# One block from projection to experts: routing between the shared expert's steps, norm centered on ScalarE, scaled and shifted on GpSimd

## Chip, cores and metric

One core of a Trainium2 chip runs the whole program. The metric is device time in microseconds (us) of one launch, smaller is better. Engines: TensorE (PE) multiplies, VectorE (DVE), ScalarE (ACT) and GpSimd (POOL) work on tiles of 128 partitions, SyncE (SP) mostly issues DMAs. Each engine runs its own list of instructions in order; they meet at semaphores.

## What is computed

Two adaptive layer-norm blocks in a row on x of 4 x 512 tokens with 512 features. The change lies in the first one:

```python
mod = silu(c) @ wmod                 # six rows of 512 per batch and layer (shifts, scales, gates)
x = x + gate_a * (ctx @ Wproj.T + bproj)          # ctx: 16-head attention
h = layernorm(x) * (1 + scale_b) + shift_b        # eps 1e-5
probs = softmax(h @ gate_w)          # 8 experts, top 2, capacity 320 per expert and choice
out = sum over the 2 choices: prob * (expert_e(h) + branch_e(h))   # dropped beyond capacity
out = out + 0.2 * (shared(h) + shared_branch(h))
# expert: gelu(h @ w1 + b1) @ w2 + b2, hidden size 2048; branch: gelu(h @ wd) @ wu, rank 32
```

Everything is float32; the large products are made of three products of a high and a low part each. The second block (another attention, a router over eight smaller experts) is left as it is, but for its six modulation rows.

## The kernel before

The program is a row of blocks with a barrier between two: `project_qkv` (norm, q, k, v of four batches), `attention0`, `project_and_norm0`, `route` (layer 0), `experts0`, then the second layer. B is 4 batches, TB is 4 tiles of 128 tokens a batch, NT is 16 tiles, KC is 4 chunks of 128 features.

`project_qkv` works batch by batch. PE makes q and k for four groups of heads, turns the next batch's normed x in between, then makes v. The products of the modulation rows of layer 0 (`Modulation.multiply`) follow after batch 0; DVE finishes the rows (`finish`) in batch 1, SP stores them. Layer 1's six rows are made in `route`.

`project_and_norm0` loops over batches. PE projects a batch ahead (`project`), DVE adds the bias (L952), POOL multiplies by the gate (L781), DVE adds to x (`NormPass.add`, L789), takes statistics, ACT the root (L801), DVE centers (L809), POOL scales (L816), DVE shifts (L822), SP stores h (L908), PE turns h (L860) and multiplies with the router's weights (`RouterPass.tensor`, L851), ACT takes both out (L873, L875). h and the gate's and scale's tiles have one buffer each, so their loads (`load_gate`, `load_mod`) wait for the batch before.

`route` is one long line of small DVE operations from logits to rows of the dispatch buffer, with an Exp on ACT and two counting products on PE in it; behind the latter PE makes layer 1's modulation rows.

`experts0` runs twelve passes v: four of the shared expert (one batch each, h read back from `h_rows0`) and eight experts. A pass turns x (`turn`), makes the narrow branch (`hidden(0, None, ...)`), then 16 steps: `hidden(a)` makes chunk a of the hidden layer, ACT takes Gelu, DVE splits it; `output(a - 1)` adds a chunk to the result. DVE splits the first weight, ACT and POOL the second (high part L1499, low part L1368). SP loads weights four chunks at a time and, in pass 0, also h for the scatter into the dispatch buffer, whose DMAs POOL issues between its splits.

## Time and profile before

| | |
|---|---|
| median of three runs | 2712.43 us (2709.84 to 2712.99) |
| the profiled execution | 2711.42 us, span 2709.8 us, mean granted PE clock 0.912 |
| PE busy | 2274.1 us, 84% of the span |
| DVE, ACT, POOL busy | 1195.3, 740.0, 740.1 us |
| DMA | 337.70 MB, mean 125 GB/s |

A row of the timeline gives start, length, engine, line, operation, output<-inputs and, in brackets, how long the engine sat idle before it and what ended that. A window row gives each engine's busy time with the number of instructions, the granted clock of PE (1.00 is 2.4 GHz, 0.50 is 1.2 GHz), and the busy share and rate of the DMA engines. "SPq" is a DMA issued by SP.

### The profile page before, as it was taken

The numbers are of one execution on the slowest core, as the hardware profiler recorded it, in microseconds if no ns is written. First come the engines' busy times: TensorE is split into PE (matmuls) and PEld (weight loads), VectorE is DVE, ScalarE is ACT, GpSimd is POOL, SyncE is SP. The second block draws the span as 40 slices with busy tenths as digits, with TensorE's granted clock in tenths as the row PEclk, the third lists the DMA queues.
The fourth block names the chain that finished last, engine by engine and source line by source line (L and its number), as shares of the span: only waits on it lengthen the run. The fifth ranks groups of instructions, "written<-read, shape, count | busy, mean of one in ns | idle before, by whom it ended". The sixth has DMA issues, their size and how long they took to land. (4 is left out here: it accounts for less than half of the span.)

```text
span 2709.8 us, 31077 instructions
## 1 busy us (share of the span) xinstructions
PE 2274.1 (84%) x10163; PEld 1636.1 (60%) x10164; DVE 1195.3 (44%) x1894; ACT 740.0 (27%) x1270; POOL 740.1 (27%) x617
## 2 busy tenths in 40 slices
PE   6976888795899999999999999999756770899980
PEld 4662333253678778989878898887524440566640
DVE  3324777576443444333445434344257752111114
ACT  4223555411222223222222322222222220121211
POOL 0002666542432222111122211121244414000016
PEclk9987999996899999999999999999877775999995
DMA  6347666123741333121322313212242216421115
GB/s 248 140 144 198 184 184 197 40 74 142 276 176 77 135 131 126 67 104 62 135 110 86 135 53 143 104 62 115 101 161 86 85 43 250 165 70 62 66 59 189
DMA packets 105526, 337.70 MB, mean 125 GB/s; under 512 B 10320, under 2 KB 10704, under 8 KB 89232
## 3 DMA queue, kind: packets, MB, share of 16 engines
q1 hardware_dynamic: 79216, 253.31, 27.8%
q0 software_dynamic: 18736, 64.50, 6.4%
q10 hardware_dynamic: 7504, 19.01, 1.8%
q8 instruction: 37, 0.61, 0.1%
q14 instruction: 33, 0.27, 0.0%
HBM read 240.62 MB, written 96.03 MB: 124 GB/s over the span
## 5 line engine op out<-in xcount | busy, mean ns | idle before, releaser
L1368 POOL TENSOR_TENSOR e_w_lo<-e_w_raw,e_w_hi 128x512 fp32r<-128x512 f32 x192 | 257.9, 1343 | 951.3 <-ACT e_w_hi L1499 951.3
L1401 PE MATMUL e_h<-e_x_hi,e_w_hi 128*128 128x512 f32 (+1 forms) x1024 | 361.3, 353 | 13.4 <-ACT e_branch_g_raw L1491 11.6
L1403 PE MATMUL e_h<-e_x_hi,e_w_lo 128*128 128x512 f32 (+1 forms) x1024 | 359.5, 351 | 0.0
L1402 PE MATMUL e_h<-e_x_lo,e_w_hi 128*128 128x512 f32 (+1 forms) x1024 | 359.2, 351 | 0.0
L1593 DVE CAST e_g_hi<-e_g_raw 128x640 fp32r<-128x640 f32 (+1 forms) x192 | 91.1, 474 | 606.6 <-ACT e_g_raw L1491 606.0
L1438 PE MATMUL e_y<-e_w_hi,e_g_hi 128*128 128x512 f32 x832 | 329.1, 396 | 0.0
L1439 PE MATMUL e_y<-e_w_lo,e_g_hi 128*128 128x512 f32 x832 | 324.7, 390 | 0.0
L1440 PE MATMUL e_y<-e_w_hi,e_g_lo 128*128 128x512 f32 x832 | 324.4, 390 | 0.0
L1491 ACT ACTIVATE e_g_raw<-e_h,e_b_sb 128x512 f32<-128x512 f32 (+1 forms) x256 | 155.9, 609 | 444.2 <-PE e_h L1403 437.9
L1499 ACT ACTIVATE e_w_hi<-e_w_raw 128x512 fp32r<-128x512 f32 x192 | 121.4, 632 | 381.8 <-PE e_y L1440 376.5
L1401 PEld LDWEIGHTS e_h<-e_x_hi,e_w_hi 128*128 128x128 f32 x1024 | 193.1, 189 | 43.1 <-ACT e_branch_g_raw L1491 11.2
L559 POOL TENSOR_TENSOR a_prob_sums<-a_prob 128x512 f32<-128x512 f32 x128 | 167.6, 1326 | 146.8 <-ACT a_prob L687 144.8
L1402 PEld LDWEIGHTS e_h<-e_x_lo,e_w_hi 128*128 128x128 f32 x1024 | 193.4, 189 | 22.1
L1403 PEld LDWEIGHTS e_h<-e_x_hi,e_w_lo 128*128 128x128 f32 x1024 | 193.3, 189 | 20.7
L714 DVE TENSOR_REDUCE a_max<-a_scores 128x2 f32<-128x1024 f32 x128 | 153.8, 1222 | 108.3 <-PE a_scores L578 108.3
L2022 PE MATMUL e_gu_psum<-e_wgu,e_xt 128*128 x624 | 199.8, 464 | 0.9 <-ACT e_xt L2072 0.9
L1440 PEld LDWEIGHTS e_y<-e_w_hi,e_g_lo 128*128 128x128 f32 x832 | 156.2, 188 | 33.4
L687 ACT ACTIVATE a_prob<-a_scores_t 128x512 f32<-128x512 f32 x256 | 144.4, 596 | 115.7 <-PE a_scores_t L593 109.0
L1438 PEld LDWEIGHTS e_y<-e_w_hi,e_g_hi 128*128 128x128 f32 x832 | 156.3, 188 | 29.3
L1439 PEld LDWEIGHTS e_y<-e_w_lo,e_g_hi 128*128 128x128 f32 x832 | 156.4, 188 | 28.5
L2022 PEld LDWEIGHTS e_gu_psum<-e_wgu,e_xt 128*128 128x128 f32 x624 | 116.3, 192 | 69.9 <-issue 20.6
L1595 DVE TENSOR_TENSOR e_g_lo<-e_g_raw,e_g_hi 128x640 fp32r<-128x640 f32 (+1 forms) x192 | 150.0, 781 | 6.6
(229 smaller groups left out, 3210.6 us busy)
## 6 DMA issues: line engine op xcount, KB each, us to landing
e_w_raw<-in_w SPq DMA_DIRECT2D x96, 1024.0 KB, 6.8
dispatch<-zero_rows POOLq DMA_DIRECT2D x19, 1024.0 KB, 9.6
qk_parts<-a_parts SPq DMA_DIRECT2D x16, 1024.0 KB, 4.3
a_stacks<-qk_parts SPq DMA_DIRECT2D x32, 512.0 KB, 7.9
wmod_sb<-in_wmod SPq DMA_DIRECT2D x12, 1024.0 KB, 11.9
e_x_raw<-dispatch SPq DMA_DIRECT2D x8, 1280.0 KB, 8.4
expert_out<-e_y_sb ACTq DMA_DIRECT2D x8, 1280.0 KB, 8.5
e_x<-dispatch SPq DMA_DIRECT2D x39, 256.0 KB, 2.6
```

What stands on the lines that cost most here:

```text
L559: pool.tensor_tensor(sums[:, p, a, :], prob[:, 2 * p, a, :], prob[:, 2 * p + 1, a, :], ALU.add).then_inc(summed, 1)
L714: dve.tensor_reduce(mx[:, 2 * s:2 * s + 2], sc[:, n % 2, :, :], AX.X, ALU.max).then_inc(max_done, 1)
L1368: pool.tensor_tensor(w2l[:, c % 2, :], w2_raw[:, c // GROUP % 2, c % GROUP, :], w2h[:, c % 2, :].bitcast(F32), ALU.subtract).then_inc(w2_s ...
L1401: pe.matmul(out, wh[:, c, :], xh[:, c, rows], start=(c == 0), stop=False)
L1402: pe.matmul(out, wh[:, c, :], xl[:, c, rows], start=False, stop=False)
L1403: mm = pe.matmul(out, wl[:, c, :], xh[:, c, rows], start=False, stop=(c == KC - 1))
L1438: pe.matmul(y[:, t, :], sh, wh, start=False, stop=False)
L1439: pe.matmul(y[:, t, :], sh, wl, start=False, stop=False)
L1440: mm = pe.matmul(y[:, t, :], sl, wh, start=False, stop=last)
L1491: act.activation(dst[:, rows], hb[0:width, i, 0:n], ACT.Gelu, bias=bias).then_inc(gelu_done, 2 // len(parts))
L1595: dve.tensor_tensor(lo, raw, hi.bitcast(F32), ALU.subtract).then_inc(g_split, 1)
L2022: mm = pe.matmul(pgu[:, 2 * p + which, 0:INNER], xt[:, p, c, :], w, start=(c == 0), stop=(c == KC - 1))
```

## The change

`project_and_norm0`, `route` for layer 0 and `experts0` become one block, `project_and_experts0`. All twelve modulation rows are made in `project_qkv` (groups 1 and 2 after batch 0, 3 and 4 after batch 1, 5 after batch 2). The norm's centering moves from DVE to ACT with two columns that DVE makes (`columns`, `center_by_columns`); POOL does scale and shift (`scale_and_shift`). PE projects ten tiles, then router 0, four tiles, router 1, two tiles; routers 2 and 3 and the counting products run inside the shared expert's pass 0. The steps of the routing stand between the DVE steps of passes 0 (`chances`, `choices`) and 1 (`rows`), the scatters are issued in pass 2. The first two groups of the shared expert's weights are loaded ahead of the projection. x's tile, the result's tile, the scatter ring and the routing tables lie in the memory of `ctx_t`. Passes 1 and 2 are written out on SP, POOL and DVE; they stay a loop on PE and ACT. Two more sets of semaphores are retired. The core of the diff:

```diff
-        mods = Modulation(k, st, 0, ((SA, CA), (GA, SB_), (CB, GB)), 4)
+        mods = Modulation(k, st, [[(layer, n) for n in pair] for layer in range(2)
+                                  for pair in ((SA, CA), (GA, SB_), (CB, GB))], 4)
...
-                        if b == 1 and j == 2:
-                            mods.store(sp, 1)
-                            mods.store(sp, 2)
+                        if b > 0 and j == 2:
+                            for g in MOD_GROUPS[b - 1]:
+                                mods.store(sp, g)
...
+                    if b + 1 < B - 1:
+                        for g in MOD_GROUPS[b + 1]:
+                            mods.load_w(sp, g)
...
-                        mods.multiply(pe, 1)
-                        mods.multiply(pe, 2)
+                    if b < B - 1:
+                        for g in MOD_GROUPS[b]:
+                            mods.multiply(pe, g)
...
-                        if b == 1 and j == 0:
-                            mods.finish(dve, 1)
-                            mods.finish(dve, 2)
+                        if b > 0 and j == 0:
+                            for g in MOD_GROUPS[b - 1]:
+                                if g > Modulation.BANKS:
+                                    mods.wait_stored(dve, g - Modulation.BANKS)
+                                mods.finish(dve, g)
...
+    def columns(self, dve, b):
+
+        dve.wait_ge(self.sd_done, self.before + b + 1)
+        dve.wait_ge(self.centered, self.count(b))
+        dve.reciprocal(self.rstd[:, :], self.sd[:, :]).then_inc(self.rstd_done, 1)
+        dve.wait_ge(self.rstd_done, self.before + b + 1)
+        dve.scalar_tensor_tensor(out=self.bias[:, :], in0=self.mean_var[:, :, 0], scalar=-1.0, in1=self.rstd[:, :],
+                                 op0=ALU.mult, op1=ALU.mult).then_inc(self.bias_done, 1)
+
+    def center_by_columns(self, act, b):
+        act.wait_ge(self.bias_done, b + 1)
+        for i in range(TB):
+            act.activation(self.h[:, i, :], tile_of(self.k.x, b * TB + i), ACT.Identity, scale=self.rstd[:, i:i + 1],
+                           bias=self.bias[:, i:i + 1]).then_inc(self.centered, 1)
...
+    def scale_and_shift(self, pool, b):
+        self.wait_mod(pool, b)
+        for i in range(TB):
+            pool.wait_ge(self.centered, self.count(b, i + 1))
+            pool.tensor_tensor(self.h[:, i, :], self.h[:, i, :], self.mod[:, 1, :], ALU.mult).then_inc(self.scaled, 1)
+            pool.wait_ge(self.scaled, self.count(b, i + 1))
+            pool.tensor_tensor(self.h[:, i, :], self.h[:, i, :], self.mod[:, 2, :], ALU.add).then_inc(self.h_ready, 1)
...
+        late = ctx_t.rearrange("p j b s -> p (j b) s")
+        scatter = Scatter(k, st, 0, h_rows, routing, k.dispatch, ring=late[:, 10:14, :])
         assert NT == FC
-        x_raw = sb("x_raw", [P, 5, D])
+        wproj, bias = sb("wproj", [P, KC, D]), sb("bproj", [P, D])
+        x_raw, y_sb = late[:, 0:5, :], late[:, 5:10, :]
...
+                        if not (isinstance(v, int) and v == 0 and g < 2):
+                            done = FC * v + (GROUP * (g - 1) if g >= 2 else 0)
+                            sp.wait_ge(w1_split, done)
+                            sp.wait_ge(w2_split, done)
+                            load_weights(w, g)
...
+                        if isinstance(v, int) and v == 2:
 
                             for t in range(GROUP * g, GROUP * (g + 1)):
                                 scatter.load(sp, t)
...
+                sp.dma_start(wproj[:, :, :], ins["wproj"]).then_inc(proj_loaded, 16)
+                sp.dma_start(bias[:, :], ins["bproj"].broadcast_to([P, D])).then_inc(proj_loaded, 16)
+                norm.load_gate(sp, 0)
+                norm.load_mod(sp, 0)
+                router.load(sp)
+                sp.dma_start(wd_raw[:, :, :], ins["wd"]).then_inc(small_loaded, 16)
+                sp.dma_start(b1[:, :], ins["b1"]).then_inc(small_loaded, 16)
+                load_branch(0)
+                load_weights(0, 0)
+                load_weights(0, 1)
+                for b in range(B):
+                    if b + 1 < B:
+                        norm.load_gate(sp, b + 1)
+                    for i in range(TB):
+                        sp.wait_ge(norm.h_ready, norm.count(b, i + 1))
+                        sp.dma_start(h_rows(b, i), norm.h[:, i, :]).then_inc(stored, 16)
+                    if b + 1 < B:
+                        norm.load_mod(sp, b + 1)
+                    if b == 0:
+                        sp.wait_ge(stored, 16 * TB)
+                        load_x(0, 4)
+                sp.wait_ge(stored, 16 * NT)
+                loops(sp, body, written_out=True)
...
+                        if isinstance(v, int) and v == 0 and c == 1:
+                            norm.scale_and_shift(pool, B - 1)
+                        if isinstance(v, int) and v == 2:
+                            pool.wait_ge(rows_done, 1)
                             scatter.scatter(pool, c)
...
+                for b in range(B):
+                    norm.gate(pool, b)
+                    if b > 0:
+                        norm.scale_and_shift(pool, b - 1)
+                loops(pool, body, written_out=True)
...
+                            router.tensor(pe, 2)
+                            for a in range(2, STEPS - 1):
+                                hidden(a, a % 2, used)
+                                output(a - 1, (a - 1) % 2, used)
+                                if a == 5:
+                                    router.tensor(pe, 3)
+                            count()
+                            return last_steps(used)
...
+                for n in range(10):
+                    project(n // TB, n % TB)
+                router.tensor(pe, 0)
+                for n in range(10, 14):
+                    project(n // TB, n % TB)
+                router.tensor(pe, 1)
+                for n in range(14, NT):
+                    project(n // TB, n % TB)
                 for c in range(KC):
                     turn(0, 4, c, first=True)
...
+                def center(b):
+                    act.wait_ge(router.t_full, router.count(b))
+                    act.wait_ge(stored, 16 * TB * b)
+                    norm.center_by_columns(act, b)
...
+                                if c == 0:
+                                    router.scalar(act, 2)
+                                    center(B - 1)
+                                if c == 4:
+                                    router.scalar(act, 3)
+                                if c == 7:
+                                    act.wait_ge(exp_in, 1)
+                                    act.activation(logits[:, :, :], logits[:, :, :], ACT.Exp).then_inc(exp_out, 1)
...
+                for b in range(2):
+                    norm.root(act, b)
+                    center(b)
+                    router.scalar(act, b)
+                norm.root(act, 2)
+                center(2)
                 take_x(0, 4)
+                norm.root(act, 3)
                 loops(act, body)
...
+                def project(b, tiles):
+                    for i in tiles:
+                        dve.wait_ge(proj_full, TB * b + i + 1)
+                        dve.tensor_tensor(norm.delta[:, i, :], y[:, i, :], bias[:, :], ALU.add
+                                          ).then_inc(norm.delta_ready, 1)
...
+                def beside(v, a):
+
+                    if v == 0 and a == 7:
+                        chances()
+                    if v == 0 and 9 <= a <= 14:
+                        next(chosen, None)
+                    if v == 1 and 1 <= a <= 12:
+                        next(placed, None)
...
+                dve.wait_ge(proj_loaded, 32)
+                project(0, range(TB))
+                for b in range(B):
+                    norm.add(dve, b)
+                    norm.statistics(dve, b)
+                    if b + 1 < B:
+                        project(b + 1, range(0, 2))
+                    norm.columns(dve, b)
+                    if b + 1 < B:
+                        project(b + 1, range(2, TB))
+                    if b == 2:
+                        split_branch(0, 0)
+                        split_x(0, 4)
+                loops(dve, body, written_out=True)
...
         project_qkv(k)
-        k.retire("q_", "mod0_", "ln1_")
+        k.retire("q_", "mod_", "ln1_")
         k.x = k.sb("x_resid", [P, NT, D])
         with ExitStack() as ctx_stack:
             ctx_t = k.sb("ctx_t", [P, QUADS, B, S], stack=ctx_stack)
-            if phases >= 1:
-                attention0(k, ctx_t)
-            if phases >= 2:
-                project_and_norm0(k, ctx_t, logits, h_rows0)
-        if phases >= 2:
-            route(k, "rt0", 0, logits, routing)
-        if phases >= 3:
-            experts0(k, routing, scatter(0, k.dispatch))
+            attention0(k, ctx_t)
+            k.retire("a0_", "x_", "zero_")
+            project_and_experts0(k, ctx_t, logits, routing)
+        k.retire("p_", "rt0_", "r0_", "e0_")
```

## Rows read from the trace of the kernel before

**Rows 1.** Windows by stage: each engine's busy us (instructions), PE clock, DMA share, GB/s.
```profile
538.00:644.00 106.00, 87.08 (x320) 52.28 (x320) 74.82 (x100) 16.38 (x29) 46.64 (x32) 0.82 0.29 82
...
644.00:674.30 30.30, 11.88 (x52) 2.97 (x52) 20.45 (x93) 3.04 (x4) 1.50 (x8) 0.61 0.52 211
...
674.30:701.80 27.50, 14.57 (x44) 9.16 (x45) 9.82 (x18) 5.46 (x8) 6.08 (x5) 0.57 0.94 346
...
701.80:1947.00 1245.20, 1221.97 (x6045) 1034.86 (x6044) 539.19 (x893) 342.09 (x573) 284.25 (x219) 1.00 0.29 109
```

**Rows 2.** Timeline (start, us, engine, line) from projection to the shared expert.
```profile
543.82 29.59 PE L928 MATMUL proj_psum<-wproj_sb,ctx_t 128*128 128x512 f32 x64 [11.03 <-DMA bproj_tile<-in_bproj]
...
682.41 1.97 PE L1394 MATMUL e_h<-ident,e_x_raw 128*128 128x128 f32 x8 [14.60 <-DMA e_x_raw<-h_rows]
...
688.95 0.64 PE L1401 MATMUL e_h<-e_x_hi,e_wd_hi 128*32 128x512 f32 x1 [1.41 <-DVE e_x_lo L1566]
...
694.47 1.28 ACT L1491 ACT_TABLE_LOAD   x1 [6.29 <-PE e_h L1403]
...
696.49 0.47 PE L1401 MATMUL e_h<-e_x_hi,e_w_hi 128*128 128x512 f32 x1 [2.21 <-ACT e_branch_g_raw L1491]
```

**Rows 3.** Timeline of the first stage: modulation products, statistics, transposes of x.
```profile
49.20 1.95 PE L356 MATMUL a_gen<-ident,ln_x 128*128 128x128 f32 x8 [2.28 <-ACT ln_x L293]
...
69.41 7.04 PE L150 MATMUL mod_psum<-wmod_sb,c_t_silu 128*4 128x512 f32 x32
...
91.23 2.46 DVE L416 BATCH_NORM_STATS2 ln_stats<-ln_x 128x6 f32<-128x512 f32 x4
...
97.72 1.97 PE L356 MATMUL a_gen<-ident,ln_x 128*128 128x128 f32 x8 [4.59 <-ACT ln_x L293]
```

**Rows 4.** Timeline where the first stage ends and the attention begins.
```profile
190.99 0.33 SPq L278 DMA_DIRECT2D v_rows<-a_v_out  x1
...
196.16 5.21 POOL L547 MEMSET a_stacks<- 1x6144 f32 x1 [162.11 <-POOLq L95]
```

**Rows 5.** Timeline of TensorE: four projection tiles each, after router 0 and 1.
```profile
579.63 13.98 PE L928 MATMUL proj_psum<-wproj_sb,ctx_t 128*128 128x512 f32 x32
...
600.00 16.77 PE L928 MATMUL proj_psum<-wproj_sb,ctx_t 128*128 128x512 f32 x32
```

**Rows 6.** Timeline: the root of batch 0.
```profile
567.05 0.30 ACT L801 ACTIVATE n_sd<-n_mean_var,eps 128x4 f32<-128x4 f32 x1 [27.72 <-DVE n_mean_var L797]
```

**Rows 7.** Timeline of the first stage: ScalarE centers a batch.
```profile
10.33 2.93 ACT L293 ACTIVATE ln_x<-ln_x,ln_shift,ln_rstd 128x512 f32<-128x512 f32 x4 [0.44 <-DVE ln_shift L424]
```

**Rows 8.** Tile views, min/median/max ns: operations; then landing of gates, of h stores.
```profile
L781 POOL TENSOR_TENSOR n_delta<-n_delta,n_mod x16: 1263/1279/1722, 550.2 to 620.3; 128x512 f32<-128x512 f32 x16
...
L816 POOL TENSOR_TENSOR n_h<-n_h,n_mod x16: 1426/1443/1717, 568.3 to 631.8; 128x512 f32<-128x512 f32 x16
...
DMA to landing us min/median/max: 3.1/4.9/7.8
...
DMA to landing us min/median/max: 2.1/2.1/2.3
```

**Rows 9.** Timeline of router 0: first and last transposes, logits taken.
```profile
573.25 0.60 PE L860 MATMUL r_t_psum<-ident,n_h 128*128 128x128 f32 x4
...
577.41 0.63 PE L860 MATMUL r_t_psum<-ident,n_h 128*128 128x128 f32 x4
...
579.91 0.18 ACT L875 COPY logits<-r_l_psum 128x32 f32 x1 [1.24 <-PE r_l_psum L851]
```

**Rows 10.** Timeline: two steps' first matmuls; the page's costliest groups: DVE, idle us.
```profile
772.58 0.39 PE L1401 MATMUL e_h<-e_x_hi,e_w_hi 128*128 128x512 f32 x1
...
778.02 0.39 PE L1401 MATMUL e_h<-e_x_hi,e_w_hi 128*128 128x512 f32 x1
...
L1593 DVE CAST e_g_hi<-e_g_raw 128x640 fp32r<-128x640 f32 (+1 forms) x192 | 91.1, 474 | 606.6 <-ACT e_g_raw L1491 606.0
```

**Rows 11.** Windows, columns as in the first group: batch 3's router.
```profile
634.00:640.00 6.00, 5.83 (x29) 5.86 (x30) 1.27 (x3) 1.38 (x3) 0.00 (x0) 0.50 0.35 131
```

More of the change, by code:

```diff
@@ L130, in load_c, with place, slot, rows_to @@
+    def place(self, buf, row):
+        first, g = self.spot[row]
+        return buf[first:first + B, g % self.BANKS, :]
+    def slot(self, row):
+        return self.order.index(row) % self.slots
+    def rows_to(self, g):
+        return sum(len(group) for group in self.groups[:g + 1])
     def load_c(self, eng):
-        eng.dma_start(self.c_t[:, :, :], self.k.ins["c_t"][:, self.layer]).then_inc(self.c_loaded, 16)
+        eng.dma_start(self.c_t[:, :, :, :], self.k.ins["c_t"]).then_inc(self.c_loaded, 16)
@@ L825, with __init__ @@
 class RouterPass:
-    def __init__(self, k, st, name, w_name, norm, logits, before=0):
+    def __init__(self, k, st, name, w_name, norm, logits, before=0, banks=None):
         self.k, self.norm, self.logits, self.w_name, self.before = k, norm, logits, w_name, before
@@ L1006, in wait_done, with route1 @@
             eng.wait_ge(s, 16 * 2 * self.uses(NT))
-def route(k, name, layer, logits, routing, make_scatter=None, tile_expert=None, weights=None):
+def route1(k, logits, routing, make_scatter, tile_expert, weights):
+    name, layer = "rt1", 1
     nc = k.nc
@@ L1062, in _ @@
             def _(sp):
-                if layer == 0:
-                    mods.load_c(sp)
-                    for g in range(2):
-                        mods.load_w(sp, g)
-                    for g in range(2):
-                        mods.store(sp, g)
-                    mods.wait_stored(sp)
-                else:
-                    for t in range(NT):
-                        scatter.load(sp, t)
+                for t in range(NT):
+                    scatter.load(sp, t)
             @block.gpsimd
@@ L1109, in _ @@
                           stop=True).then_inc(counted, 1)
-                if layer == 0:
-                    for g in range(2):
-                        mods.multiply(pe, g)
             @block.vector
@@ L1186, in _ @@
+                step(dve.tensor_tensor(cmp[:, :, :], tiles, starts, ALU.is_ge))
+                step(dve.tensor_reduce(te[:, :], cmp[:, :, :], AX.X, ALU.add))
+                step(dve.tensor_scalar(tile_expert[:, 0, :], te[:, :], -1.0, None, ALU.add))
+                step(dve.tensor_scalar(tile_expert[:, 1, :], te[:, :], float(weights.FIRST + 1),
+                                       float(weights.all_loaded),
+                                       ALU.is_ge, ALU.mult))
                 step(dve.tensor_tensor(ket(prod), ket(onehot),
@@ L1380, in turn @@
                         pe.wait_ge(x_loaded, 16 * v + 16)
+                        if first:
+                            pe.wait_ge(router.t_taken, 2 * TB)
                     elif c in (None, 1):
@@ new lines, in step, with over_e, ket, line @@
+                def step(ins):
+                    routing.steps += 1
+                    ins.then_inc(step_done, 1)
+                    dve.wait_ge(step_done, routing.steps)
+                def over_e(ap):
+                    return ap.rearrange("p (t a) -> p t a", a=1).broadcast_to([P, NT, E])
+                def ket(ap):
+                    return ap.rearrange("p k e t -> p (k e) t")
+                def line(ap):
+                    return ap.rearrange("p k e t -> p (k e t)")
+                top, total_p, inv = (stat[:, n, :] for n in range(3))
```

423 lines of the change are left out of this document (219 added, 204 removed).

## Prediction

> **What bounds the kernel now.** I read the windows by stage first [rows 1]. From 701.8 to 1947 us the experts keep TensorE (PE) busy 1222 of 1245 us at full clock, so nothing that other engines do there can gain much. Ahead of them lie three stages that are chains of waits: the projection with norm and router (538 to 644 us; PE 82% busy, clock 0.82), the routing with the second layer's modulation rows (644 to 674 us; PE 12 of 30 us) and the start of the experts (674 to 702 us, clock 0.57, DMA 0.94 busy with weights that were not asked for earlier). I take them as one path, from the first projection matmul at 543.8 us to the first full step of the shared expert, the hidden layer's chunk that starts at 696.5 us [rows 2]. The change competes for these 152.7 us. I measure it at that matmul, then add what it puts into the expert steps behind it, and what it adds before.
>
> **The change, part by part.** All times are those of the profiled execution, in the clock of before.
>
> *Modulation of layer 1.* It leaves the routing stage, where its cost is part of the path above, and comes into the first stage as three more groups. There two groups took PE from 69.4 to 76.4 us, back to back with the projections on both sides [rows 3]: 3.5 us a group, three groups 10.5 us. Nothing hides this; PE works without a gap there but for the wait on the centered x. That wait was 2.3 us for batch 1 and 4.6 us for batch 2, where VectorE (DVE) first worked off two groups of rows [rows 3]. Batch 3 now gets such rows ahead of it too, fewer (seven DVE operations against ten); some 0.6 us, between 0 and 2.3. SyncE (SP) is moved past a queue here: 4 MB of weights, and waits for two products of PE, now stand ahead of the load of batch 2's x. SP gets past at about 77.5 us; 5 MB from 73 us at the 346 GB/s of [rows 1] have landed at 88.5 us, and DVE wants x at 91.2 us [rows 3]. Cover 2.7 us; if the stores take bandwidth, up to 3 us are lost. I take none. Sum: +11.1 us.
>
> *Two more retirements of semaphores*, one behind the attention and one behind the experts. Before shows one: from the issue of the last v store to the next block's memset lie 5.2 us [rows 4], in which a 1 MB store lands. So between 0 and 5.2 us each, nearer to the lower end; I take 0.6 each, +1.2 us.
>
> *The projection, new order.* PE no longer waits for the norm before each batch: ten tiles, router 0, four tiles, router 1, two tiles. Eight tiles took 29.6 us from 543.8 us (first at half clock) [rows 2], one tile at full clock 3.5 us [rows 5]; so tile 9 ends at 580.4 us. Batch 0's root is at 567.1 us as before [rows 6]; with two projections taken in between, the two columns are ready at 568.8 us, and ScalarE (ACT) centers in 2.9 us (the same form took that in the first stage [rows 7]), till 571.7. What paces from here is GpSimd (POOL). Its multiply takes 1.28 us alone and 1.43 us beside DVE work [rows 8]. Before it had eight a batch (gate and scale); now it has twelve, since the shift comes from DVE, and each shift waits for its own scale. The wait between two dependent POOL operations isn't shown for this form; I take 0.07 us, so one batch's scale and shift cost 8 x 1.35 = 10.8 us (12.0 at 1.43).
>
> Step by step: the gate of batch 1 waits for tile 7 (573.4 us), is done at 575.4; scale and shift of batch 0 to 586.2. Router 0 ends 2.4 us after its last tile of h (last transposes to logits took 2.7 us [rows 9]), 588.6. Then SP decides: it stores h (landing 2.1 us [rows 8]), waits for that, loads batch 0's x for the expert, and only then the gate of batch 2, which lands 4.9 us after issue [rows 8] (3.1 to 7.8), at 594.4. POOL waits there, since its queue has gate 2 ahead of scale 1. Gate 599.5, scale and shift of batch 1 to 610.3, router 1 to 613.5 (half a us of doubt on either side for the clock). PE's tiles 10 to 13 are done by 605 and lie beside this. Tiles 14 and 15 take 7.0 us at full clock; after a pause four tiles took 16.8 instead of 14.0 us [rows 5], so up to 2.8 more, I take 1.4: 621.9. Turning x for the expert took 6.5 us (682.4 to 688.95 [rows 2]): 628.4. DVE stands in its queue behind this with batch 3's add (2.8 to 5.4 us, the latter beside POOL, I take 4.0), statistics and columns (91.2 to 97.7 us less 2.9 of centering = 3.6 [rows 3, 7]); ACT takes batch 3's root before the expert's first Gelu, and PE's narrow branch is hidden in that. 636.0. From the Gelu table's load to the first full step 2.0 us [rows 2]: 638.0 us against 696.5. Gain 58.5 us.
>
> *Inside the shared expert's first pass.* PE now runs there what stood ahead: router 2 and router 3, 6.7 us each at full clock (573.25 to 579.9 [rows 9]); the counting products, two of half a projection matmul's width (14.0/16 = 0.87 us [rows 5]), 0.9 us. GpSimd's scale and shift of batch 3 stands in its queue ahead of the low half of chunk 1's second weight: after router 2, ACT centers (first tile 0.8 us), POOL needs 10.8 us and 1.3 for the weight, 12.9 us in all; PE has one and a half steps of 5.44 us [rows 10], 8.2 us, before it needs that weight: it waits 4.7 us (0 to 6). Three pauses (two routers, this wait) can each be followed by half clock: 0 to 2.8 us each [rows 5], I take 1.5. The routing's vector steps are spread over the steps of passes 0 and 1, where DVE has 3.2 us idle a step (606.6 us before 192 instructions [rows 10]); no piece there is longer than that, so I cost them at nothing. Uncovered, they are the 20 us that DVE was busy in the routing stage [rows 1], modulation included. The Exp in their midst costs ACT two table loads of 1.3 us [rows 2], inside a step. Scatters move from pass 0 to pass 2 with the same queue around them, nothing. Sum: 6.7 + 6.7 + 0.9 + 4.7 + 4.5 = 23.5 us given back.
>
> **A rule against it.** POOL's scale took 1.43 us beside DVE's operations and its gate 1.28 us at the median [rows 8]. The Trainium skill, "GPSIMD Engine Reference", section "1. Specifications", says GpSimd shares its SBUF interfaces with VectorE and contends with DVE instructions that have two SBUF inputs; DVE's residual adds are such and now lie beside scale and shift. By that rule three passes of 12.0 instead of 10.8 us count, and the time would be 2692 us, inside the forecast's band; the trace agrees as far as the 1.43 goes.
>
> **The sum.** 2711.4 us (the profiled execution, span 2709.8; the median of the three is 2712.4, 0.04% more, and I leave that aside) + 11.1 + 1.2 - 58.5 + 23.5 = 2688.7 us, say 2689.
>
> **Rivals.**
> 1. *The pauses cost nothing.* Router and waits end before the clock falls, and the weight on GpSimd is covered by a late step: -4.5, -4.7 and -1.4 us, 2678 us. For it: router 0 of before was followed by four tiles at full clock [rows 5]. Against it: router 1 was not.
> 2. *The clock stays at half* from router 1 until the wait for the weight is over. Before, batch 3's router ran at 0.50 [rows 11]. Tiles 14 and 15 then take 14 us (+5.6), the routers double (+13.4), router 1's end +2.4: 2710 us, no change.
> 3. *The pair on GpSimd is slow.* Each shift waits for its scale through a semaphore, and POOL's queue is the pace in batches 0, 1 and 3: 24 operations lie on the path. Each us more per operation costs 24 us; at 2.5 us an operation instead of 1.35 the time is 2716 us, slower. It decides from 2.3 us (2711.4 reached). Against it: the longest such operation of before is 1.72 us [rows 8], which gives 2698.
> 4. *The routing isn't hidden*: DVE's pieces push its weight splits behind PE's need, and it does not do what it says. With 16 us of it on PE's path 2705 us. Against it 3.2 us of idle a step.
>
> **How the numbers follow.** Forecast (2681 to 2698) 0.60; rival 1 (2671 to 2681) 0.14; rival 2 and mixtures on its side (2698 to 2712) 0.17; rival 4 0.05; rival 3 0.04. Bounds of the terms: all low, 2676; all high (scale and shift 12.0, gate load 7.8, late x, full half-clock price), 2704. The range 2676 to 2704 leaves out the far end of rival 1, half of rival 2 and rival 3, about 2 in 10. A measurement of this kernel tells about 0.2%, 5.4 us, from no change: faster (below 2707) 0.91, same 0.05, slower 0.04.
>
> **What would show it.** In the profile of after: the first stage's PE longer by 10 to 13 us; tile 9's end near 580 plus that shift; GpSimd with hardly an idle us between 575 and 633 (shifted) but for one wait of some 8 us on a gate load; the first full step some 94 us behind the first projection matmul instead of 152.7; in the first pass two router blocks of 6 to 9 us and one PE wait of 3 to 6 us on the second weight's low half; DVE's routing without a PE wait behind it. I am wrong if the wait on GpSimd is longer than the routers together, if x of batch 2 comes late, or if the clock of the stretch from router 1 on lies near 0.5.

## The result, and the profile after

The changed kernel takes 2699.8 us in the median of eleven runs (2694.8 to 2706.9), the kernel before 2710.3 us beside it (2706.8 to 2713.0): ratio 0.9961, 95% interval 0.995 to 0.9972, 10.5 us less. The forecast was 2689 us, 23 us less. The direction holds and the time lies in the range, but less than half of the gain came. The profiled execution of after took 2705.2 us, span 2703.4.

The timeline of after answers to [rows 2, 4 and 5]: the last v store, ten, four and two projection tiles, the second half of turning x, the first full step, and the copy of the first pass's result.

```profile
204.25 0.35 SPq L289 DMA_DIRECT2D v_rows<-a_v_out  x1
...
559.69 36.48 PE L1478 MATMUL e_y<-e_wproj,ctx_t 128*128 128x512 f32 x80 [11.34 <-DMA e_bproj<-in_bproj]
607.50 15.86 PE L1478 MATMUL e_y<-e_wproj,ctx_t 128*128 128x512 f32 x32
635.71 8.54 PE L1478 MATMUL e_y<-e_wproj,ctx_t 128*128 128x512 f32 x16
...
649.17 1.97 PE L1382 MATMUL e_h<-ident,ctx_t 128*128 128x128 f32 x8 [4.04 <-DVE e_x_lo L1615]
664.45 0.76 PE L1389 MATMUL e_h<-e_x_hi,e_w_hi 128*128 128x512 f32 x1 [7.54 <-ACT e_branch_g_raw L1525]
...
780.05 2.06 ACT L1568 COPY ctx_t<-e_y 128x512 f32<-128x512 f32 x4
```

The windows by stage (columns as in [rows 1]): projection to the last tile, turning x to the first full step, the first pass.

```profile
554.00:644.00 90.00, 77.84 (x224) 43.13 (x225) 36.39 (x59) 15.82 (x26) 43.57 (x38) 0.83 0.46 136
644.00:664.40 20.40, 7.46 (x29) 4.05 (x27) 17.44 (x26) 4.54 (x8) 13.01 (x9) 0.70 0.27 77
664.40:780.00 115.60, 110.97 (x504) 91.89 (x504) 53.72 (x130) 33.59 (x53) 33.69 (x24) 0.92 0.22 83
```

In the second window PE works 7.5 of 20.4 us while DVE is busy for 17.4 and POOL for 13.0. The timelines of these two carry most of what follows. First GpSimd: scale and shift of batch 0 (first and last row), the gate of batch 2, scale of batch 1, the slowest scale of batch 2.

```profile
591.72 1.72 POOL L855 TENSOR_TENSOR n_h<-n_h,n_mod 128x512 f32<-128x512 f32 x1
...
602.00 1.26 POOL L857 TENSOR_TENSOR n_h<-n_h,n_mod 128x512 f32<-128x512 f32 x1
614.59 5.39 POOL L799 TENSOR_TENSOR n_delta<-n_delta,n_mod 128x512 f32<-128x512 f32 x4 [11.32 <-DMA n_mod<-mod_rows]
619.94 1.71 POOL L855 TENSOR_TENSOR n_h<-n_h,n_mod 128x512 f32<-128x512 f32 x1
...
654.98 1.74 POOL L855 TENSOR_TENSOR n_h<-n_h,n_mod 128x512 f32<-128x512 f32 x1
```

SyncE issued the load for which that gate waited behind the 1 MB load of x:

```profile
605.30 0.38 SPq L1270 DMA_DIRECT2D ctx_t<-h_rows  x1
605.74 0.49 SPq L780 DMA_DIRECT2D n_mod<-mod_rows  x1
```

Then VectorE: statistics of batch 2, the branch's last split, two splits of x, batch 3's adds, a copy of a weight with GpSimd idle and one beside the pair of batch 3.

```profile
624.02 2.47 DVE L812 BATCH_NORM_STATS2 n_stats<-x_resid 128x6 f32<-128x512 f32 x4
...
646.75 1.64 DVE L1602 TENSOR_TENSOR e_wu_b_stack<-e_wu_b_raw,e_wu_b_stack 33x512 fp32r<-33x512 f32 x1
648.42 1.29 DVE L1615 TENSOR_TENSOR e_x_lo<-e_h,e_x_hi 128x512 fp32r<-128x512 f32 x2
...
652.41 6.52 DVE L807 TENSOR_TENSOR x_resid<-x_resid,n_delta 128x512 f32<-128x512 f32 x4
...
662.74 0.43 DVE L1630 CAST e_w_hi<-e_w_raw 128x512 fp32r<-128x512 f32 x1
...
684.55 1.51 DVE L1630 CAST e_w_hi<-e_w_raw 128x512 fp32r<-128x512 f32 x1
```

The same marks in two executions of before and in seven of after (the kernel itself twice, and five experiments below that leave most stretches alone: gate2_ahead, x1_early, no_retires, mods_twice, tiles12) give this ledger, in us; means of after omit a run that changes the stretch (gate2_ahead and tiles12 edit the chain and did not move it; without them its mean is 105.6):

| stretch | before | after, mean (range) | forecast | measured |
|---|---|---|---|---|
| start to last v store | 191.0, 192.4 | 203.5 (202.1 to 204.5) | +11.1 | +11.8 |
| v store to first load of the attention | 5.2, 5.2 | 5.6 | 0 | +0.4 |
| attention, with the added retirement behind it | 341.7, 343.2 | 339.9 (338.1 to 344.3) | +0.6 | -2.5 |
| first projection matmul to first full step ("the chain") | 152.7, 154.3 | 105.7 (104.8 to 106.3) | -58.5 | -47.8 |
| first full step to the first pass's copy | 91.8, 92.0 | 116.0 (115.6 to 116.4) | +23.5 | +24.1 |
| on to the last store of the experts | 1158.9, 1155.2 | 1159.7 (1157.6 to 1163.7) | 0 | +2.6 |
| that store to the first load of the combine | 5.5, 5.5 | 6.8 | +0.6 | +1.3 |

The measured column adds up to -10.1 us. Not in it are the 5.5 to 5.9 us from the first load of the projection to its first matmul, and the second layer (757.2 and 757.6 us before, 753.3 to 759.1 in these executions of after). The attention runs the same instructions as before, and its difference lies within what one kernel shows from execution to execution. Of the later passes, 1 and 2 now carry the rows of the routing and the scatters as well: from copy to copy they take 95.05 and 94.95 us in after, 95.06 and 95.00 in before; where the +2.6 us of the whole stretch lie stays open. Of the other stretches all but one came out within 1 us. The chain alone is short by 10.7 us.

The median of before beside the experiments lay between 2709.3 and 2712.1 us, so times of different experiments compare to 2 or 3 us only; the readings below go by the stretches first.

### The profile page after: what moved, and what is told of

Same layout as the page of the kernel before. It is cut to its first block and busy times, and to the rows that moved or that the text cites. A ratio compares the mean times of both kernels' runs of the same rounds, so it can differ in the third digit from the quotient of the medians.

```text
span 2703.4 us, 30798 instructions
## 1 busy us (share of the span) xinstructions
PE 2286.6 (85%) x10163; PEld 1642.8 (61%) x10164; DVE 1173.9 (43%) x1866; ACT 747.2 (28%) x1282; POOL 761.4 (28%) x632
## 5 line engine op out<-in xcount | busy, mean ns | idle before, releaser
L1389 PE MATMUL e_h<-e_x_hi,e_w_hi 128*128 128x512 f32 (+1 forms) x1024 | 364.0, 355 | 19.6 <-ACT e_branch_g_raw L1525 17.4
L1389 PEld LDWEIGHTS e_h<-e_x_hi,e_w_hi 128*128 128x128 f32 x1024 | 194.4, 190 | 49.2 <-ACT e_branch_g_raw L1525 11.8
```

The source lines that it names most:

```text
L1389: pe.matmul(out, wh[:, c, :], xh[:, c, rows], start=(c == 0), stop=False)
```

## The experiments

**The terms outside the chain.** Both kernels once more without an edit; the layer-1 products twice (first edit); no added retirements (the other two):

```diff
-        for c in range(KC):
+        for c in list(range(KC)) * (2 if g >= self.BANKS else 1):
...
-            k.retire("a0_", "x_", "zero_")
...
-        k.retire("p_", "rt0_", "r0_", "e0_")
```

> The changed kernel as it is, a second profiled execution of it. The eleven times of the first measurement lie between 2694.8 and 2706.9 us (median 2699.8), those of the kernel before between 2706.8 and 2713.0. If the missing gain comes from fixed waits (the gate load of batch 2 behind the load of x, VectorE's adds beside GpSimd's pair), the same steps show the same lengths here: first projection matmul to first full step 103 to 106 us, first full step to the shared expert's first store 115 to 117 us. If it comes from pieces at half clock that fall differently from execution to execution, these two lengths differ from 104.8 and 115.6 us by 3 us or more, as the time does.

Measured: 2699.1 us, ratio 0.9961 (0.9946 to 0.9976); chain 106.2, first pass 116.0. The steps repeat. What differs between the two profiled executions is the attention, 344.3 and 338.8 us: the first one was 5.5 us above its median, and the attention's instructions are those of before.

> The kernel before, a second profiled execution. In the changed kernel's the attention took 337.5 to 344.3 us and the first stage ended at 202.2 to 204.8 us, for the same instructions; the kernel before has shown one value of each, 341.7 and 191.0. If these spreads are of every execution, the attention lies between 337 and 345 us here too, and the first stage ends between 189 and 193 us; the chain from the first projection matmul to the first full step is within 2 us of 152.7 and the first pass within 1 us of 91.8.

Measured: 2712.5 us; attention 343.2, chain 154.3, first pass 92.0, and the last v store, in SyncE's timeline, at 192.4:

```profile
192.42 0.33 SPq L278 DMA_DIRECT2D v_rows<-a_v_out  x1
```

> PE computes the three groups of layer 1's modulation rows in the first stage twice, with the same result. Theory (nothing hides them, 3.5 us a group): the last v store of the first stage comes 10 to 11 us later, at 212.5 to 215.5 us (202.2 to 204.8 in the eight profiled executions with them once). Rival (a part is hidden by the waits for the centered x, or the loads of their weights are what paces): under 8 us later.

Measured: the last v store moves to 215.1, 11.6 us behind the mean (SyncE's timeline):

```profile
215.05 0.36 SPq L289 DMA_DIRECT2D v_rows<-a_v_out  x1
```

Nothing hides these products, as forecast; a group costs some 3.9 us rather than 3.5.

> The two added retirements of semaphores, behind the attention and behind the experts, are left out. From the last store of the experts to the first load of the combine 6.8 us passed in every execution of the changed kernel, 5.5 before. Theory (the difference is the retirement's price, and the one behind the attention costs the same): that stretch is 5.4 to 5.6 us again, and the kernel 1.5 to 2.7 us faster. Rival (the store itself lands later than before): it stays at 6.8 us.

Measured: the stretch is 5.46 us again (1937.75 to 1943.21), so the retirement behind the experts costs 1.3 us. The one behind the attention can be read between its last row and the next block's first load: 0.98 us in after, 0.29 without the retirement, here and in before. It costs 0.7 us, so the two together 2.0 us where 1.2 were forecast, and not the same price each as the theory had it. The time, 2703.9 us in one run, tells nothing of so small a difference. The two ends of the stretch behind the experts, in the timelines of ScalarE's queue and of SyncE:

```profile
1937.75 0.39 ACTq L1571 DMA_DIRECT2D expert_out<-ctx_t  x1
```
```profile
1943.21 0.38 SPq L1790 DMA_DIRECT2D c_shared_rows<-shared_out  x1
```

Those behind the attention, in the timelines of VectorE and SyncE, first after, then before:

```profile
552.48 0.69 DVE L740 TENSOR_TENSOR ctx_t<-a_ctx_raw,a_rec 128x512 f32<-128x512 f32 x1
```
```profile
554.15 0.36 SPq L1300 DMA_DIRECT2D e_wproj<-in_wproj  x1
```
```profile
536.91 0.69 DVE L723 TENSOR_TENSOR ctx_t<-a_ctx_raw,a_rec 128x512 f32<-128x512 f32 x1
```
```profile
537.89 0.36 SPq L897 DMA_DIRECT2D wproj_sb<-in_wproj  x1
```

**VectorE beside GpSimd.** The pair of batch 2 (its scale and shift) waits for batch 3's adds:

```diff
                     if b > 0:
+                        if b == B - 1:
+                            pool.wait_ge(norm.added, NT)
                         norm.scale_and_shift(pool, b - 1)
```

> GpSimd's scale and shift of batch 2 waits until VectorE has added batch 3's rows, and so no longer runs beside the split of the branch (1.23 and 1.64 us for operations that took 0.29 and 0.69 us in the first pass) and the four adds (6.52 us). Theory (the two engines slow each other where both work on SBUF): the two splits take 1.0 instead of 2.9 us, the adds 2.8 to 4 us instead of 6.5, so the first full step comes 4 to 5 us earlier; the pair then lies beside the first splits of the expert, which costs 1 to 3 us of it: 2696 to 2698 us. Rival (the adds are slow for their own sake, or wait for their operands): they stay at 6 us or more, and the first full step moves by under 1 us.

Measured: 2694.5 us, ratio 0.995 (0.9935 to 0.9964); chain 99.4, first pass 116.4. Its DVE timeline, the same two operations as above, then a weight split that the moved pair now meets:

```profile
637.44 0.69 DVE L1604 TENSOR_TENSOR e_wu_b_stack<-e_wu_b_raw,e_wu_b_stack 33x512 fp32r<-33x512 f32 x1
...
641.89 2.48 DVE L807 TENSOR_TENSOR x_resid<-x_resid,n_delta 128x512 f32<-128x512 f32 x4
...
648.69 1.64 DVE L1634 TENSOR_TENSOR e_w_lo<-e_w_raw,e_w_hi 128x512 fp32r<-128x512 f32 x1
```

The adds fall from 6.5 to 2.5 us, the split from 1.64 to 0.69, and the slow operation is now the one beside the pair. The theory holds and was priced too low: the chain gains 6.3 us. The branch's first split stays at 1.23 us: it still runs beside the last gate row of batch 3.

**The gate of batch 2**, for which GpSimd waits 11.3 us. Its load ahead of the load of x:

```diff
-                    if b + 1 < B:
+                    if b + 1 < B and b != 1:
                         norm.load_gate(sp, b + 1)
...
+                        norm.load_gate(sp, 2)
                         sp.wait_ge(stored, 16 * TB)
                         load_x(0, 4)
```

> SyncE issues the gate of batch 2 ahead of its wait for batch 0's four h stores and of the 1 MB load of x, not behind them. Theory (this load is on the path; it landed 11.3 us after the last shift of batch 0, forecast 8.2): GpSimd's wait of 11.3 us ends when the delta rows of tiles 10 and 11 are there, since PE runs those two tiles behind router 0; that is some 2.5 to 3 us earlier, and the first full step with it: 2697 us. Rival (the gate of batch 2 has other cover: its delta rows come just as late): under 0.7 us, 2699 to 2700 us.

Measured: 2700.7 us, ratio 0.9964 (0.995 to 0.9978), chain 106.0: the theory falls. The timelines of SyncE, with the load, and of POOL tell why:

```profile
600.28 0.43 SPq L780 DMA_DIRECT2D n_mod<-mod_rows  x1
```

```profile
607.45 3.84 POOL L799 TENSOR_TENSOR n_delta<-n_delta,n_mod 128x512 f32<-128x512 f32 x3 [8.53 <-DMA n_mod<-mod_rows]
613.46 1.64 POOL L799 TENSOR_TENSOR n_delta<-n_delta,n_mod 128x512 f32<-128x512 f32 x1 [2.17 <-DVE n_delta L1657]
```

Counted from the first projection matmul the gate starts 1.8 us earlier than in after and 2.6 earlier than in after_again; then its last row waits for tile 11, and it ends where it ended (60.8 us after that matmul, 60.3 in after).

The pair of batch 1 ahead of that gate in GpSimd's queue:

```diff
+                    if b == 2:
+                        norm.scale_and_shift(pool, 1)
                     norm.gate(pool, b)
-                    if b > 0:
+                    if b in (1, 3):
                         norm.scale_and_shift(pool, b - 1)
```

> GpSimd takes scale and shift of batch 1 ahead of the gate of batch 2 instead of behind it. The gate's load issued earlier moved nothing (the wait shrank from 11.1 to 8.5 us, and then the last gate row waited 2.2 us for PE's tile 11), so GpSimd idles 9 to 11 us there for one of two things. Theory (its queue order is the price: batch 1 is centered by about 49 us after the first projection matmul, but stands behind a gate that cannot start before 55 us): scale and shift of batch 1 end some 8 to 10 us earlier, router 1 too, and the chain from the first projection matmul to the first full step falls from 105.5 us to 95 to 98 us: 2690 to 2693 us. Rival (the gate, moved behind, now ends later and holds batch 2's adds, so that tiles 14 and 15 and the turn wait for VectorE): the chain stays above 102 us, 2697 to 2700 us.

Measured: 2696.7 us, ratio 0.9931 (0.9914 to 0.9948), chain 98.6, a little short of the theory's 95 to 98; the time misses the theory's 2690 to 2693, in six runs from 2686 to 2701. GpSimd's idle time there is on the path.

Two more tiles ahead of router 0:

```diff
-                for n in range(10):
+                for n in range(12):
                     project(n // TB, n % TB)
                 router.tensor(pe, 0)
-                for n in range(10, 14):
+                for n in range(12, 14):
```

> PE computes tiles 10 and 11 ahead of router 0 instead of behind it; nothing else. Theory (gate load and tile 11 are two covers of the same wait): GpSimd still waits for the gate's load, which lands 55 us after the first projection matmul as before, the last gate row waits no more, and the chain to the first full step stays at 104 to 106 us (105.4 in the mean of eight executions). Rival (tile 11 alone is the price): the chain falls by 3 us or more.

Measured: 2700.3 us, ratio 0.9962 (0.9946 to 0.9978), chain 106.3. So there are two covers, waits that hide each other, and taking away the other one alone shows nothing either; GpSimd's timeline:

```profile
608.94 5.82 POOL L799 TENSOR_TENSOR n_delta<-n_delta,n_mod 128x512 f32<-128x512 f32 x4 [11.28 <-DMA n_mod<-mod_rows]
```

That edit, and the gate's load ahead of the h stores:

```diff
-                    if b + 1 < B:
-                        norm.load_gate(sp, b + 1)
+                    if b == 0:
+                        norm.load_gate(sp, 1)
+                        norm.load_gate(sp, 2)
+                    if b == 2:
+                        norm.load_gate(sp, 3)
                     for i in range(TB):
                         sp.wait_ge(norm.h_ready, norm.count(b, i + 1))
```

> The same, and the gate of batch 2 loaded ahead of batch 0's h stores, as soon as the gate of batch 1 is used. Theory (both covers gone): GpSimd works off the gate of batch 2 right behind the pair of batch 0, by 50 to 51 us after the first projection matmul instead of 61, its pair of batch 1 follows by 62 to 63 instead of 72.6, and the chain falls by 8 to 11 us, to 94 to 97 us: 2688 to 2691 us. Rival (batch 1's centered rows or batch 2's adds come due next, since ScalarE centers batch 1 only behind router 0 and the stores): 3 us or less.

Measured: 2694.8 us, ratio 0.9944 (0.9928 to 0.9959), chain 98.9. Both covers gone, the gate runs in two pieces in GpSimd's timeline:

```profile
597.72 2.50 POOL L799 TENSOR_TENSOR n_delta<-n_delta,n_mod 128x512 f32<-128x512 f32 x2
605.22 2.94 POOL L799 TENSOR_TENSOR n_delta<-n_delta,n_mod 128x512 f32<-128x512 f32 x2 [5.01 <-DVE n_delta L1659]
```

It is done 54.1 us after the first matmul (608.2 less 554.0) instead of 60.3 (620.0 less 559.7). The gain, 6.8 us, is smaller than expected because a third wait comes forward: the deltas of tiles 10 and 11 stand on VectorE behind the columns of batch 1, which need ScalarE's root behind router 0.

**Both together**, the edits of tiles12_gate and of pair2_late:

> The changed kernel with tiles 10 and 11 ahead of router 0, the gate of batch 2 loaded early, and the pair of batch 2 behind batch 3's adds; the pairs stay on GpSimd. Each alone brought the chain from 105.4 to 98.9 and to 99.4 us. Theory (two separate prices that make up what the forecast missed): 92 to 94 us, at the 94.2 us that were forecast, and 2687 to 2689 us. Rival (one price seen twice): 97 us or more, 2691 us or more.

Measured: 2688.2 us, ratio 0.9908 (0.9889 to 0.9926). The chain is 94.6 us, from 552.92 to 647.47, where 94.2 was forecast; the adds are short. From its timelines, the first projection matmul, the adds and the first full step:

```profile
552.92 7.53 PE L1483 MATMUL e_y<-e_wproj,ctx_t 128*128 128x512 f32 x13 [11.45 <-DMA e_bproj<-in_bproj]
```
```profile
638.97 2.49 DVE L807 TENSOR_TENSOR x_resid<-x_resid,n_delta 128x512 f32<-128x512 f32 x4
```
```profile
647.47 0.50 PE L1394 MATMUL e_h<-e_x_hi,e_w_hi 128*128 128x512 f32 x1 [3.03 <-DVE e_w_lo L1637]
```

6.3 and 6.8 us alone, 11.1 together: two nearly separate prices, and together about what the forecast of the chain missed. The first pass is 113.5 us here instead of 116.0, at a granted clock of 0.94 instead of 0.92; neither edit aimed at that.

**The first pass's wait of 4.1 us.** In pair3_spread GpSimd takes batch 3 a tile a chunk (first edit), in x1_early SyncE loads x and branch of the second pass ahead of batch 3's stores (the other two), in spread_x1 both hold:

```diff
-                        if isinstance(v, int) and v == 0 and c == 1:
-                            norm.scale_and_shift(pool, B - 1)
+                        if isinstance(v, int) and v == 0 and 1 <= c <= TB:
+                            norm.scale_and_shift(pool, B - 1, [c - 1])
...
-                        if g == 1 and after:
+                        if g == 1 and after and not (isinstance(v, int) and v == 0):
...
+                    if b == B - 1:
+                        sp.wait_ge(xt_split, 4)
+                        sp.wait_ge(branch_split, 2)
+                        sp.wait_ge(stored, 16 * 3 * TB)
+                        load_x(1, 4)
+                        load_branch(0)
```

> GpSimd takes scale and shift of batch 3 one tile at a time, behind the low halves of the second weights of chunks 0 to 3, instead of all four tiles ahead of chunk 1's. A tile needs 2.9 us and a low half 1.3, together less than a step of 5.44 us. Theory (PE's wait of 4.1 us is for that low half, and the half clock behind it costs more): the wait goes, and the first pass shortens by 4 to 6 us: 2694 to 2696 us. Rival (VectorE's splits of the hidden layer, which took 9.3 us for six operations beside the pair, are what comes last there): the wait turns into waits for VectorE of together 2 us or more, and the pass shortens by under 2.5 us.

> SyncE loads x and branch of the second pass ahead of batch 3's four h stores, not behind them. VectorE waited 6.2 us for that branch in the first pass, and it ended no wait of PE. Theory (that wait is hidden by PE's wait of 4.1 us for GpSimd's low half): no change, 2698.5 to 2700 us, PE's wait of 4.1 us stays. Rival (VectorE's wait holds PE as well): the first pass falls by 2 us or more from 115.9 us.

> Both: scale and shift of batch 3 one tile a chunk, and x and branch of the second pass loaded ahead of batch 3's stores. The first alone made the pass 4 us longer: PE's wait of 4.1 us went, but one of 10.7 us for VectorE's weight split came, which stood behind a branch load that SyncE issues behind batch 3's stores. Theory (the two waits covered each other; with both causes gone PE waits for neither): the first pass falls from 115.9 to 110 to 112 us, 2693.5 to 2696 us. Rival (something else comes due, VectorE slowed by GpSimd's pair above all): waits of 3 us or more remain, 2697 us or more.

Measured: pair3_spread 2707.2 us, ratio 0.9992 (0.9981 to 1.0003), first pass 119.9; x1_early 2698.1 us, 0.9948 (0.9933 to 0.9963), 116.1; spread_x1 2696.8 us, 0.9932 (0.9915 to 0.9949), 109.8. PE's waits in the pass, in this order (total, times, longest us): first after, then pair3_spread, x1_early and spread_x1.

```profile
PE e_y L1428 <- POOL e_w_lo L1340: 4.1, 1, 4.1
```
```profile
PE e_h L1389 <- DVE e_w_lo L1632: 10.7, 1, 10.7
```
```profile
PE e_y L1434 <- POOL e_w_lo L1346: 4.1, 1, 4.1
```
```profile
PE e_h L1395 <- DVE e_w_lo L1638: 1.3, 1, 1.3
```

What held VectorE in pair3_spread, from its timeline:

```profile
699.19 0.23 DVE L1597 CAST e_wd_hi<-e_wd_raw 128x128 fp32r<-128x128 f32 x1 [12.36 <-DMA e_wu_b_raw<-in_wu_b]
```

Taking the wait away alone made the pass 4 us longer, since SyncE loads the next pass's branch only behind batch 3's stores and VectorE's queue holds the weight splits behind that branch; loading it early alone changed nothing; both together gave 6.2 us. Of the 7.4 us by which pair3_spread's median lies above after's, 4 lie in the first pass; where the rest lies stays open.

**Half of the change undone, and a better version.** Shifts of batches 0 and 1 on VectorE, GpSimd scales only:

```diff
-                    if b > 0:
+                    if b in (1, 2):
+                        norm.scale(pool, b - 1)
+                    if b == 3:
                         norm.scale_and_shift(pool, b - 1)
...
                         project(b + 1, range(2, TB))
+                    if b < 2:
+                        norm.shift(dve, b)
```

> The shift of batches 0 and 1 goes back to VectorE (as it was), GpSimd only scales there; batches 2 and 3 stay on GpSimd. GpSimd's pair took 11.5 us a batch. Theory (GpSimd's queue paces both batches, as forecast): scale takes 4 x 1.4 us and the last shift 1 to 1.6 us behind it, so h is there 4 us earlier in each batch, but batch 1's start is held by tile 11, so the chain from the first projection matmul to the first full step falls by 4 to 7 us: 2692 to 2695 us. Rival (VectorE is then the one in the way: batch 1's and batch 2's adds wait behind the shifts): no gain or a loss, 2699 to 2703 us.

Measured: 2688.0 us, ratio 0.991 (0.9896 to 0.9924), chain 94.0. More than expected. From the first scale to the last shift batch 0 takes 7.0 us (584.23 to 591.2), by the timelines of GpSimd and VectorE; the pair took 11.5:

```profile
584.23 5.83 POOL L849 TENSOR_TENSOR n_h<-n_h,n_mod 128x512 f32<-128x512 f32 x4
```
```profile
585.60 5.60 DVE L863 TENSOR_TENSOR n_h<-n_h,n_mod 128x512 f32<-128x512 f32 x4 [2.67 <-POOL n_h L849]
```

Behind router 0 GpSimd does not pace any more, as PE's timeline shows: router 0 is over 42.6 us after the first projection matmul instead of 47.8, then PE runs tiles 10 to 13 and router 1 without a wait for GpSimd, and router 1 is over at 64.7 us instead of 76.0.

```profile
552.74 36.33 PE L1480 MATMUL e_y<-e_wproj,ctx_t 128*128 128x512 f32 x80 [11.36 <-DMA e_bproj<-in_bproj]
...
595.34 16.59 PE L1480 MATMUL e_y<-e_wproj,ctx_t 128*128 128x512 f32 x32
...
617.47 8.81 PE L1480 MATMUL e_y<-e_wproj,ctx_t 128*128 128x512 f32 x16
```

The routers' last 16 products took 2.6 and 1.9 us here, at granted clocks of 0.69 and 1.00, and 3.4 each in after, at 0.50.

> Four changes at once on the changed kernel: shifts of batches 0 and 1 on VectorE (the chain fell by 11.9 us), the pair of batch 2 behind batch 3's adds (6.4 us), the pair of batch 3 spread over four chunks, with x and branch of the second pass loaded ahead of batch 3's stores (6.1 us in the first pass). If the three prices are of separate stretches, they add up: chain 87 to 89 us, first pass 110 us, 2675 us. Rival (the same idle time is counted twice, since the pair of batch 2 comes late into the first pass and its router, moved earlier by 12 us, waits for it): first pass 113 us or more, 2679 us or more.

Measured: 2684.6 us, ratio 0.9901 (0.9884 to 0.9917); chain 90.2, first pass 110.3. The stretches of shift and first pass add up; of the 6 us for the pair of batch 2 only 4 are left in the chain, because the first full step now waits for VectorE's weight split beside that pair, as PE's timeline shows:

```profile
646.02 0.79 PE L1398 MATMUL e_h<-e_x_hi,e_w_hi 128*128 128x512 f32 x1 [4.38 <-DVE e_w_lo L1641]
```

Chain and first pass are 21 us shorter than in after, the median only 15.2, and the 2675 us of the theory were not reached; in the profiled execution the second layer took 759.6 us, 2.4 more than the mean of after, and where the rest lies stays open.

The last version adds to these the two edits of tiles12_gate.

> The four changes of the best version so far (chain 90.2 us, first pass 110.3, 2684.6 us) with these two. Theory (the wait for the gate, 12.4 us of GpSimd in the version with shifts on VectorE, is still on the path there): the chain falls by 4 to 8 us more, 2677 to 2681 us. Rival (with scale alone on GpSimd, PE's own order of tiles and routers is what paces): under 2 us, 2683 to 2685 us.

Measured: 2682.7 us, ratio 0.99 (0.9883 to 0.9917); chain 89.9, first pass 109.8. The rival is right: with the shift on VectorE the gate of batch 2 is no longer what paces, since in the version before it PE already went from tile 13 into router 1 without a wait for GpSimd.

## Why the prediction was wrong

*The ledger.* First stage and first pass were right in mechanism and nearly in size: +11.1 forecast, +11.8 measured; 23.5 against 24.1, with the wait for the low half of chunk 1's weight at 4.1 (forecast 4.7). The retirements cost 2.0 us where I took 1.2. Another 0.4 us behind the first stage, where a retirement stood already, was not forecast. The routing on VectorE ends no wait of PE in passes 0 and 1.

*The step that failed* is "Gain 58.5 us", the chain from 152.7 to 94.2; it gained 47.8. Two terms of it were mis-sized. I put them as "add (2.8 to 5.4 us, the latter beside POOL, I take 4.0)", with the branch's splits at nothing, and as the gate of batch 2, "which lands 4.9 us after issue [rows 8] (3.1 to 7.8), at 594.4". In the execution of after shown above the marks of the forecast come later by these amounts: the gate of batch 2 by 3.4 us, the turn of x with the branch's splits in it 2.0, adds to columns 2.6; besides the two pairs 0.7 each, the end of router 1 1.0 and all else 0.2. Together they are 10.6 us, and the first three make 8.0 of them.

*The adds.* They took 6.5 us, outside my bounds, and 2.5 alone. The trace shows what slows and what does not: an add or split with both operands in SBUF took some 1.64 instead of 0.69 us beside GpSimd's pair, copies in SBUF 1.35 to 1.5 instead of 0.43, while the statistics, one operand, took 2.47 us at 624.0 beside the pair and 2.47 alone, and the splits of x, one operand in PSUM, 0.65 beside it. The Trainium skill, "SBUF — State Buffer", section "Who interferes with whom", says that VectorE instructions with two SBUF inputs, and copies in certain modes, contend with GpSimd, that whoever comes first holds the shared ports for its whole instruction, and that those with one input outside such modes do not. The trace agrees as to which operations grow and which do not. I had weighed the rule of the Trainium skill's "GPSIMD Engine Reference", section "1. Specifications", but only for GpSimd's side, where I took 12% from [rows 8]; on VectorE's side, where an operation took 2.4 times as long, I gave the adds a middle value, though batches 1 to 3 of before had shown 5.4 us. The larger price lay there: adds and splits came 4.6 us later than forecast, GpSimd's two pairs 1.4. The last of those adds in VectorE's timeline of before:

```profile
617.82 5.37 DVE L789 TENSOR_TENSOR x_resid<-x_resid,n_delta 128x512 f32 x4
```

*The gate.* It landed 11.3 us after batch 0's last shift (forecast 8.2): 8.8 us after issue instead of 4.9. And where it lands is only one of two covers: tile 11, which PE runs behind router 0, brings its last row nearly as late. I followed the queue of SyncE and not that of PE for the same step, so I saw one wait where there were two, and a first experiment on one of them showed nothing. With both and the contention at the adds taken away the chain is 94.6 us and the kernel takes 2688.2 us. That agreement is of the sum: in it the gate is 1.6 us and the adds 1.5 us faster than I had put them, and the pair (11.5 against 10.8 us a batch), router 1's last products (3.4 us, half clock) and tiles 14 and 15 (9.7 against 8.4 us) are slower.

*The rivals.* Pauses that cost nothing (2678) did not come: the clock of the first pass is 0.92. A clock that stays at half did not either; from 607 to 623 us PE did four tiles in 15.9 us, between [rows 5]'s two. The slow pair: its operations took 1.26 to 1.74 us, far from the 2.3 that would decide. The routing is hidden: no wait of PE stands behind it, and pass 1 is as long as before.

## What to carry to other kernels

Before an elementwise step is moved to GpSimd, list what VectorE has in its queue beside it and price those with two SBUF operands, and copies within SBUF, at the measured time beside GpSimd, since the loss lies there more than on GpSimd. When a wait is to be removed, follow every queue that ends at the waiting instruction: two covers of nearly equal length each show nothing when removed alone, and a removed wait can let a worse one out, as SyncE's load order did in the first pass.

## What the runs showed of the hardware

The attention, with the same instructions, took 337.5 to 344.3 us in the profiled executions of after and its variants, and the second layer, which is also unchanged but for its modulation rows, 751 to 762 us; so a single profiled execution can lie 5 us beside its median for nothing that the change did. A retirement of semaphores costs 0.7 us behind the attention and 1.3 behind the experts. A gate of one row, broadcast to all partitions, took 8.8 us from issue to use behind a 1 MB load (605.7 to 614.6) and still 7.2 ahead of it (600.3 to 607.5), against a median of 4.9 and at most 7.8 in [rows 8].
